# Lent embedding rows spread over two chunks, index loads of 32, weight pieces in quarters, copies between poolings

### What is the reference?

```python
pooled = emb_table[x].sum(axis=2)             # (2048, 26, 64)
feat = pooled.reshape(x.shape[0], -1)         # (2048, 1664)
for w1, b1, w2, b2 in blocks:                 # hidden 1024, 1024, 512
    h = jax.nn.relu(feat @ w1 + b1)
    feat = jax.nn.relu(h @ w2 + b2 + feat)
return jax.nn.sigmoid(feat @ lin_w + lin_b)
```

### What does the change do?

- Lent columns. In a wide pass unit 0 lends 4 + 4 columns in chunk 7 and unit 1 lends 5 + 5 in chunk 12 (before: 4 + 4 of both units in chunk 12). A narrow pass lends 4 + 4 in chunk 12, as before. `homes_freed` lets SP, ACT and POOL fill the buffers of a unit as soon as its fields of the pass before are pooled; the two narrow passes use different buffers.
- The lent indices are loaded for a whole unit at once, turned by PE and scaled to byte addresses by DVE at the start, so that one register load takes 32 addresses of one column (before: 32 in a wide pass and 16 in a narrow one).
- Each weight piece is loaded by four DMAs, spread evenly between the rows of a stage (from 4% to 64% of them in a wide pass).
- DVE copies chunk k-1 to `feat` after it has pooled chunk k, not after all chunks, and pools 27 fields of the next wide pass (before 19) between the later matrices.

```diff
-    LENT = (4, 4)
...
+    LENT = {2: ((4, 4), (5, 5)), 1: ((4, 4),)}
+    LENT_CHUNK = {WIDE: (7, CHUNKS - 1), 1: (CHUNKS - 1,)}
...
-    BANDS = P // QUARTERS
+    LOADED = 32
...
+    def is_lent(units, g, u):
+        return g == LENT_CHUNK[units][u]
+    def home_of(p, units, u):
+        return u if units == WIDE else p - WIDE_PASSES
+    OWN = {units: [n for n, (g, u, f) in enumerate(field_order(units)) if not is_lent(units, g, u)]
+           for units in (WIDE, 1)}
+    SHARED_END = [LENT_CHUNK[WIDE][u] * WIDE * FPC + (u + 1) * FPC for u in range(WIDE)]
+    assert NARROW_PASSES == WIDE and all(len(own) % SLOTS == 0 for own in OWN.values())
...
+    def homes_freed(p, units, u):
+        if units == WIDE:
+            return fields_before(p, WIDE) + (BASE - WIDE * FIELDS + SHARED_END[u])
+        return BASE + (WIDE_PASSES - 1) * WIDE * FIELDS + SHARED_END[home_of(p, 1, u)]
...
-        return blocks * 19 * units // (WIDE * LATER)
+    DUE = {(WIDE, WIDE): 27, (WIDE, 1): 19, (1, 1): 10}
...
+                    if is_lent(units, g, u):
+                        home = home_of(p, units, u)
+                        pool.wait_ge(fields_pooled, homes_freed(p, units, u))
...
+                        for b in range(LENT[units][u][f], BAG):
+                            column(shared[:, home, f, :], b, idx, u, col + b).then_inc(pool_landed[home][f], 16)
...
             def one_pass(p, units, early, after, after_units):
                 helped = after is None
-                pool_fields(p, units, early, units * FIELDS)
                 N = units * P
-                for k in range(0 if helped else CHUNKS):
-                    dve.wait_ge(chunks_turned, p * CHUNKS + (CHUNKS + k + 1))
-                    nc.vector.tensor_copy(feat[:, k, 0:N], turned[:, k % 2, 0:N]).then_inc(feat_copied, 1)
+                for k in range(CHUNKS + 1):
+                    pool_fields(p, units, max(early, k * units * FPC), min(k + 1, CHUNKS) * units * FPC)
+                    if k and not helped:
+                        dve.wait_ge(chunks_turned, p * CHUNKS + (CHUNKS + k))
+                        nc.vector.tensor_copy(feat[:, k - 1, 0:N],
+                                              turned[:, (k - 1) % 2, 0:N]).then_inc(feat_copied, 1)
...
-                            due = fields_due(blocks, units)
+                            due = blocks * DUE[units, after_units] // LATER
                             pool_fields(after, after_units, done, due)
...
+            def fetch(p, units, u):
+                home = home_of(p, units, u)
+                act.wait_ge(fields_pooled, homes_freed(p, units, u))
                 act.sem_inc(act_fetch_begun, 1)
-                for q in range(BANDS):
-                    at = rows_at(ACT_ENGINE, 1, p, units, q)
-                    for n, (u, j, b) in enumerate(product(range(units), range(QUARTERS), range(LENT[1]))):
-                        act.dma_start(lent_home(u, 1, j, q, b), row_of(at[n])).then_inc(act_landed[u][j], 16)
+                for b, j in product(range(LENT[units][u][1]), range(QUARTERS)):
+                    at = rows_at(ACT_ENGINE, 1, units_before(p, units) + u, b, j)
+                    for n in range(LOADED):
+                        act.dma_start(lent_home(home, 1, j * LOADED + n, b), row_of(at[n])
+                                      ).then_inc(act_landed[home][j], 16)
...
+            def load_part(j, part):
...
+                to = weights[:, j % WSLOTS, (a - r0) * width:(z - r0) * width]
+                sp.dma_start(to.rearrange("p (k c) -> p k c", k=z - a),
+                             matrices[i].rearrange("(k p) c -> p k c", p=P)[:, a:z, c0 * P:c1 * P]
                              ).then_inc(weight_landed[j % WSLOTS], 16)
             def piece_used(p, j):
...
+            def next_part(p, j, part):
...
                     piece_used(p, j)
...
+                load_part((j + WSLOTS) % PIECE_COUNT, part)
+            def stage(p, units, before, first, last):
+                halves = sum(LENT[units][u][0] for u in range(units)) * QUARTERS * 2
+                parts = (WSLOTS if before is None else PIECE_COUNT) * PARTS
+                half = loaded = 0
+                for u in range(units):
+                    home = home_of(p, units, u)
+                    sp.wait_ge(fields_pooled, homes_freed(p, units, u))
+                    sp.sem_inc(sp_fetch_begun, 1)
+                    for b, j in product(range(LENT[units][u][0]), range(QUARTERS)):
+                        at = rows_at(SP_ENGINE, 0, units_before(p, units) + u, b, j)
+                        for n in range(LOADED):
+                            sp.dma_start(lent_home(home, 0, j * LOADED + n, b), row_of(at[n])
+                                         ).then_inc(sp_landed[home][j], 16)
+                            if n % (LOADED // 2) < LOADED // 2 - 1:
+                                continue
+                            half += 1
+                            due = int((half / halves - first) / (last - first) * parts + 1e-6)
+                            while loaded < min(parts, due):
+                                if before is None:
+                                    load_part(loaded // PARTS, loaded % PARTS)
+                                else:
+                                    next_part(before, loaded // PARTS, loaded % PARTS)
+                                loaded += 1
+                            if before is not None and half == halves // 4:
+                                sp.wait_ge(fields_pooled, fields_before(p, units) + BASE)
+                                load_idx(p, units, 1)
+                            if half == halves * 3 // 4 and not is_last(p):
+                                sp.wait_ge(fields_pooled, fields_before(p, units) + (BASE + IDX_HALF * units * FPC))
+                                load_idx(p + 1, 1 if into_narrow(p) else WIDE, 0)
+                assert loaded == parts
...
-            stage(0, WIDE, 1, WIDE, None, WSLOTS, BANDS * 3 // 4)
...
+            stage(0, WIDE, None, 0, 0.7)
...
-                stage(p, WIDE, p + 1, WIDE, p - 1, PIECE_COUNT, BANDS * 3 // 4)
...
-            stage(WIDE_PASSES, 1, WIDE_PASSES + 1, 1, WIDE_PASSES - 1, PIECE_COUNT, BANDS)
-            stage(WIDE_PASSES + 1, 1, None, None, WIDE_PASSES, PIECE_COUNT, BANDS * 3 // 4)
...
+                stage(p, WIDE, p - 1, 0.04, 0.64)
+            stage(WIDE_PASSES - 1, WIDE, WIDE_PASSES - 2, 0.04, 0.64)
+            assert NARROW_PASSES == 2
+            stage(PASSES - 2, 1, WIDE_PASSES - 1, 0, 1)
+            stage(PASSES - 1, 1, PASSES - 2, 0.1, 0.65)
+            for j in range(PIECE_COUNT - WSLOTS):
+                for part in range(PARTS):
+                    next_part(PASSES - 1, j, part)
```

More of the change, by code:

```diff
@@ L32, in build_rec @@
     IDX_HALF = 7
-    LENT = (4, 4)
-    LAST = CHUNKS - 1
-    OWN = FIELDS - FPC
+    LENT = {2: ((4, 4), (5, 5)), 1: ((4, 4),)}
+    LENT_CHUNK = {WIDE: (7, CHUNKS - 1), 1: (CHUNKS - 1,)}
     SLOTS = 12
     UNITS = BATCH // P
-    QUARTERS = 4
-    BANDS = P // QUARTERS
+    LOADED = 32
+    QUARTERS = P // LOADED
+    MOST = [max(some[f] for of in LENT.values() for some in of) for f in range(FPC)]
     ROW_BYTES = DIM * 4
     ROW_SHIFT = ROW_BYTES.bit_length() - 1
-    assert OWN % SLOTS == 0 and ROW_BYTES == 1 << ROW_SHIFT
+    assert ROW_BYTES == 1 << ROW_SHIFT
     matrices = [w for pair in zip(w1s, w2s) for w in pair]
@@ L58, in build_rec @@
     PIECE_COUNT = len(PIECES)
+    PARTS = 4
     assert PIECE_COUNT % WSLOTS == 0
@@ L83, in rows_before @@
     def rows_before(p, units):
-        return units_before(p, units) * (OWN // SLOTS * BAG * 16)
+        return units_before(p, units) * ((FIELDS - FPC) // SLOTS * BAG * 16)
     def field_order(units):
         return [(g, u, f) for g in range(CHUNKS) for u in range(units) for f in range(FPC)]
-    BASE = SLOTS + WIDE * FPC
+    def is_lent(units, g, u):
[6 more added lines that the diff above has]
+    assert NARROW_PASSES == WIDE and all(len(own) % SLOTS == 0 for own in OWN.values())
+    BASE = WIDE * FIELDS
+    def homes_freed(p, units, u):
+        if units == WIDE:
+            return fields_before(p, WIDE) + (BASE - WIDE * FIELDS + SHARED_END[u])
+        return BASE + (WIDE_PASSES - 1) * WIDE * FIELDS + SHARED_END[home_of(p, 1, u)]
     LATER = sum(r * c for r, c in list(zip(ROWS, COLS))[1:])
-    def fields_due(blocks, units):
-        return blocks * 19 * units // (WIDE * LATER)
+    DUE = {(WIDE, WIDE): 27, (WIDE, 1): 19, (1, 1): 10}
     ctx = ExitStack()
@@ L110, in build_rec @@
         idx_b = sb("idx_b", [P, WIDE, (CHUNKS - IDX_HALF) * FPC * BAG], r_x.dtype)
-        lent_idx = [sb(f"lent_idx_{f}", [BANDS, UNITS * QUARTERS * LENT[f]], r_x.dtype) for f in range(FPC)]
-        lent_at = [sb(f"lent_at_{f}", [BANDS, UNITS * QUARTERS * LENT[f]], r_x.dtype) for f in range(FPC)]
+        lent_idx = sb("lent_idx", [P, UNITS, FPC * BAG], r_x.dtype)
+        lent_num = sb("lent_num", [P, UNITS, FPC * BAG])
```

(187 more changed lines are left out.)

### Where does the old version spend its time?

One profiled execution on the slowest core, in us unless ns is written; L12 is line 12 of the kernel. 1 busy time (PEld: TensorE's weight loads), 2 busy tenths in 40 slices (PEclk: granted clock), 3 DMA queues, 4 the chain that ended last, 5 costly groups with the idle time before them and its releaser, 6 DMA issues.

```text
span 4145.0 us, 60722 instructions
## 1 busy us (share of the span) xinstructions
PE 1986.3 (48%) x9803; PEld 1695.0 (41%) x9803; DVE 810.9 (20%) x1356; ACT 33.4 (1%) x89; POOL 3020.2 (73%) x3206
## 2 busy tenths in 40 slices
PE   0000199302982049710697008950099401997729
PEld 0000087202861048610585007830088201886629
DVE  0010122201222113221122112220122211232301
ACT  0000000000000000000000000000000000000001
POOL 7777777777777777777777777777777777777740
PEclk9999999656996579855898558975599755998869
DMA  2222144331534324342343423434143431546535
GB/s 65 59 64 60 28 131 108 110 96 30 159 80 124 81 62 142 79 130 60 94 112 101 125 41 96 126 98 125 29 130 92 126 96 28 172 121 223 161 131 182
DMA packets 266992, 422.12 MB, mean 102 GB/s; under 512 B 94323, under 2 KB 124356, under 8 KB 266564
## 3 DMA queue, kind: packets, MB, share of 16 engines
q1 hardware_dynamic: 143456, 310.55, 23.0%
q0 software_dynamic: 102400, 105.06, 11.4%
q10 hardware_dynamic: 20708, 2.24, 2.3%
HBM read 417.57 MB, written 0.01 MB: 101 GB/s over the span
## 4 chain that ended last, share of the span: by engine, by line
POOL 45%; PE 19%; issue 17%; SPq 13%; DMA 4%; DVE 1%; POOLq 0%; ACT 0%; DVEq 0%
POOL rows L206 43%; PE sums L394 12%; SPq L525 10%; PE first_sum L364 7%; DMA rows<-in_emb_table,idx_b 2%; POOL shared L206 2%; SPq L174 2%; DMA weights<-in_w 1%; DVE pooled L260 1%; DMA rows<-in_emb_table,idx_a 0%; PE turned L347 0%; DMA shared<-in_emb_table,idx_b 0%; SPq L503 0%; DMA shared<-in_emb_table 0%; POOLq L229 0%
## 5 line engine op out<-in xcount | busy, mean ns | idle before, releaser
L206 POOL DMA_INDIRECT rows<-in_emb_table,idx_a x1792 | 1691.0, 944 | 549.2 <-issue 546.5
L206 POOL DMA_INDIRECT rows<-in_emb_table,idx_b x1280 | 1207.6, 943 | 390.6 <-issue 384.8
L364 PE MATMUL first_sum<-feat,weights 128*128 128x256 f32 (+1 forms) x1872 | 402.8, 373 | 1820.0 <-DVE feat L272 1756.5
L364 PEld LDWEIGHTS first_sum<-feat,weights 128*128 128x128 f32 x1872 | 336.8, 202 | 1863.5 <-issue 1818.9
L394 PE MATMUL sums<-hidden,weights 128*128 128x256 f32 (+1 forms) x4680 | 960.2, 366 | 159.2 <-DMA weights<-in_w 159.2
L394 PEld LDWEIGHTS sums<-hidden,weights 128*128 128x128 f32 x4680 | 824.8, 195 | 295.3 <-issue 198.9
L260 DVE TENSOR_REDUCE pooled<-rows 128x64 f32<-128x512 f32 x384 | 385.4, 1014 | 1519.9 <-DMA rows<-in_emb_table,idx_b 1240.3
L394 PE MATMUL sums<-feat,weights 128*128 128x256 f32 (+1 forms) x2808 | 563.1, 364 | 42.3 <-DMA weights<-in_w 42.3
L394 PEld LDWEIGHTS sums<-feat,weights 128*128 128x128 f32 x2808 | 497.8, 196 | 105.1 <-issue 45.0
L282 DVE SCALAR_TENSOR_TENSOR sums<-sums,vecs,feat 128x256 f32<-128x256 f32 (+1 forms) x351 | 162.6, 463 | 824.6 <-PE sums L394 817.6
L206 POOL DMA_INDIRECT shared<-in_emb_table,idx_b x128 | 120.8, 944 | 39.0 <-issue 39.0
(11 more groups left out here) (17 smaller groups left out, 20.4 us busy)
## 6 DMA issues: line engine op xcount, KB each, us to landing
shared<-in_emb_table SPq DMA_DIRECT2D x8192, 0.2 KB
shared<-in_emb_table ACTq DMA_DIRECT2D x8192, 0.2 KB
weights<-in_w SPq DMA_DIRECT2D x27, 3584.0 KB
weights<-in_w SPq DMA_DIRECT2D x27, 3072.0 KB
weights<-in_w SPq DMA_DIRECT2D x18, 3328.0 KB
weights<-in_w SPq DMA_DIRECT2D x18, 1664.0 KB
rows<-in_emb_table,idx_a POOLq DMA_INDIRECT x1792
rows<-in_emb_table,idx_b POOLq DMA_INDIRECT x1280
```

What stands on the lines that cost most here:

```text
L206: return pool.indirect_dma_start(out=to[:, at * DIM:(at + 1) * DIM], out_offset=None, in_=table, in_offset=bass.IndirectOffsetOnAxis(ap=id ...
L364: last = nc.tensor.matmul(first_sum[:, m, 0:N], block_of(j, k, m), feat[:, k, 0:N], start=(k == 0 and m % PER_BANK == 0), stop=(k == CHUNK ...
```

### What were the times without the change?

| what | before |
|---|---|
| time, median of 3 | 4148.62 us (4146.34 to 4150.23) |
| profiled execution, its own time | 4146.84 us |
| span of its trace | 4145.0 us |
| POOL busy | 3020.2 us (73%) |
| PE busy | 1986.3 us (48%) |
| DVE busy | 810.9 us (20%) |
| ACT busy | 33.4 us (1%) |
| granted TensorE clock, mean | 0.797 |
| DMA, mean | 102 GB/s |
| small row DMAs issued by SP, by ACT | 8192, 8192 |

### Faster or slower?

Slower: a run takes 2.5% more time than it did.

The changed kernel takes 4253.38 us (4252.17 to 4255.18), the kernel before 4148.42 us: a ratio of 1.0253, 95% interval 1.0237 to 1.0269. It is 105 us slower. (The profiled execution has a span of 4250.3 us against 4145.0.) TensorE's granted clock does not explain it: it was 0.774 in the profiled execution against 0.797 before, but executions of the changed kernel at 0.741 and at 0.776 took 4252.71 and 4254.04 us.

A forecast was written before the change was run, and what follows sets the result against it. The prediction took POOL's gathers to bound the kernel up to the last pass, about 4000 us of the 4145. Its terms summed as 4148.6 - 17.5 (fewer columns) - 20 (shorter tail) = 4111 us, range 4075 to 4150.

The forecast's parts named there:

- POOL loses 14 columns, 17.5 us: In the seven wide passes: POOL gathers two columns fewer in each, at 1.25 us a column, 17.5 us saved.
- The tail shrinks by some 20 us: After POOL's last gather: SP's last lent row comes 15 to 25 us later in place of 39, some 20 us gained.
- SP has 26 us of slack for its stalls: In a wide pass: SP's rows and weight loads leave about 26 us of POOL's 497 us; earlier stalls were about 50 us.
- The terms without stalls: SP's queue in a wide pass: 1152 rows take 449 us and 48 weight loads at about 0.45 us take 22 us.
- a full queue that holds SP: In a wide pass: time a full queue holds SP comes on top of its 449 and 22 us; no separate size given.
- The other side: In wide passes: quarters don't shrink stalls, SP needs some 510 us, DVE waits, kernel about 4180 us; chance of slower 0.10.

### Why was the prediction wrong?

The main cause: in a wide pass SP's queue became the bound. SP issues 1152 table rows in place of 1024 and 48 weight DMAs in place of 12, and its DMAs stall while ACT issues its own rows; that is 524 us a pass, where POOL, the bound before, needs 497. With the lent columns put back to four each and all else of the change kept, the pass fell to 499.5 us and the kernel took 4109.5 us in place of 4253.4; with SP's full share kept but ACT at one column it took 4155.2 us, bound by POOL. So it takes both SP's load and ACT's. (A pass here is the mean time of the second to the seventh wide pass. A stretch is the part of a pass between SP's first and last weight DMA.)

- **POOL loses 14 columns, 17.5 us.** The price was right: a gather stayed at 1.25 us, and with only ACT lending more (one gather less a pass) the pass went from 499.5 to 498.1 us, where 1.25 us was due. But the gain exists only as long as POOL is the bound, and in the changed kernel it was not.
- **The tail shrinks by some 20 us, as SP's last row lands 15 to 25 us behind POOL's last gather.** The direction was right, the size in neither kernel. With four columns each SP's last rows are out before POOL's last gather and the last pooling starts at 4001.6 us, not 4037.2: 36 us gained. In the changed kernel the last row landed at 4142.2 us, 29 us behind POOL's last gather, against 36 before. The time behind the wide passes did shrink by 58 us there, 643 to 585, but behind wide passes that had become 164 us longer.
- **SP has 26 us of slack for its stalls, and quartered weight loads make the stalls small enough.** This is the step that failed. The terms without stalls were fair: rows 0.40 us (459 us a pass in place of 449), weight DMAs about 0.5 us (24 in place of 22), some 483 us together. But the stalls were put below the slack without a measured reason, when the trace of before showed about 50 us for only 12 weight DMAs a pass (64 rows took 24 to 33 us with weights between them, where 0.39 us a row makes 25). Quarters did cut them: with whole pieces the kernel took 4333.1 us, 80 more. They left 33 us in the stretch, and the pass ended at 524 us. The forecast spoke of a full queue that holds SP; the runs show the stalls, not what holds it.
- **The other side, 510 us a pass and 4180 us, with a chance of 0.10.** This was the mechanism that came true, 14 us a pass too low and far too unlikely. The forecast's own 449 + 22 us and the measured stalls of 50 give 521 us: the trace alone made it the case to expect. That this comes so near to 524 is in part luck, as the stalls were smaller and the rows dearer. The forecast also had no term for ACT. ACT's rows are not free for SP: SP's stretch of 688 rows and 48 weight DMAs takes 332.7 us beside ACT's 1152 rows a pass, 316.6 beside 1024, and 299.6 beside 256 (waits for PE left out).

The last point bears on what the Trainium skill describes in "Perfetto Trace Analysis", section "DMA Instruction — HWDGE (DVE, Sync)": the block that generates descriptors is shared by two sequencers (the page draws DVE and Sync, names SP and ACT as the compiler's choice, and calls the mechanism the same), is locked for exclusive use, and the profiled time of a DMA instruction holds the wait for the lock and the generation, not the movement of data. The trace agrees as far as it goes: most row DMAs occupy SP for 0.23 us, one took 5.11 us behind a weight DMA, and the stalls of 33 us a pass vanish when ACT is nearly silent. By itself the lock isn't visible in a trace, and one thing speaks for a more particular condition: in the stretches of rows only, 352 rows take 140.30 us beside a busy ACT and 140.47 us beside an idle one. So in these runs ACT disturbs SP only where SP's weight DMAs are mixed in. Whether the lock, the queues or the DMA engines behind them cause it isn't shown. With each weight DMA cut down to one block of 128 x 128, 17 of the 33 us went; why the rest stayed is open. It was also not tried to give ACT the weights and SP the rows. With SP alone lending more, the second wide pass took 529 us and the last 499. In the second pass the stretch took 349.3 us, beside an ACT that issued without a pause until 1092 us, and from the fourth pass on 314 to 320; that ACT's pauses make this difference fits, but no run tests it.

### What carries over to other kernels?

An engine that only issues DMAs has a time budget like any other, and the busy table doesn't show it: read it from the queue's timeline, with the stalls as measured, and compare it with the period of the engine that bounds the kernel before moving work to it. Here 2 of 400 gathers a pass (2.5 us) were bought with 128 more rows on SP (51 us), whose rows and weight DMAs already took 478 of 500 us, and as many on ACT. If the sum with the measured stalls already exceeds the period, that is the forecast. A second engine that issues DMAs at the same time belongs in the sum.

### What was unexpected of the hardware?

- SP and ACT issue on separate queues, but ACT's small DMAs lengthen SP's: the stretch between SP's first and last weight DMA of a pass is 33 us longer with ACT lending 4 and 5 columns (332.7 us), and 17 us with 4 and 4 (316.6), than with 1 and 1 (299.6).
- The effects of 128 more rows a pass on SP (+50 us over the kernel with four columns each) and on ACT (+9.5 us) do not add; together they cost 144 us.
- Cutting the bytes of SP's queue from 311 to 45 MB, with all DMAs kept in number, gave back only 56 of the 105 us lost.
